# A graph network's first layer: the opening reordered, with ring reads between ScalarE's steps

## What was changed

It changes the order and the place of work in the opening, with the following parts:

- VectorE's fills of `zeros`, `g`, `fc1_all`, `w_post`, `w_nodes` and `w_tail` go from before the barrier on VectorE to behind it on GpSimd; the scaling of the weights and the split of `src` go behind the barrier too, the first after the two reductions, the second after the tables.
- The loads of `src_int` and `tile_first` go behind the barrier, between the first loads of node rows.
- ScalarE issues the read of unit 0 in the middle of block 1 and the others between later steps; the wrapped quads of unit 0 are read after pair 3.
- The first eight tiles may use units 0 and 1 only, so pair 0 waits for these two, and pair 4 for unit 2 also.
- Ranks run two blocks ahead of the loop instead of three.

```diff
+        RANK_LEAD = 2
...
             def _(sp):
-                sp.dma_start(v.src_int[:], t["src_cols"]).then_inc(first_loads, 16)
                 sp.dma_start(grid, ...).then_inc(grid_in, 16)
...
-                sp.dma_start(tile_first, t["dst_cols"][0:1, :].broadcast_to([P, TILES])).then_inc(firsts_in, 16)
...
             def _(dve):                              # before the barrier
                 for k in range(2):
                     for m in range(4):
                         dve.memset(alone[k][m][:], 0.0)
-                dve.memset(zeros[:], 0.0)
-                for k in range(2):
-                    dve.memset(g[k][:, 8:NB, S:D], 0.0)
-                dve.memset(fc1_all[:], 0.0)
-                dve.memset(v.w_post[:], 0.0)
-                dve.memset(v.w_nodes[:], 0.0)
-                dve.memset(v.w_tail[32:64, :], 0.0)
                 dve.memset(v.bucket[:, TILES:], 64.0)
                 dve.memset(v.held[0][:], 0.0)
-                dve.wait_ge(first_loads, 16 * 7)
-                dve.tensor_scalar(bucket_int, v.src_int[:], 7, None, ALU.logical_shift_right).then_inc(apart, 1)
-                dve.tensor_scalar(local_int, v.src_int[:], P - 1, None, ALU.bitwise_and).then_inc(apart, 1)
-                for weight, k in (...):
-                    dve.tensor_scalar(weight, weight, k, None, ALU.mult)
-                dve.wait_ge(apart, 2)
-                dve.tensor_copy(v.bucket[:, 0:TILES], bucket_int)
-                dve.tensor_copy(v.local[:], local_int)
...
-                for b in range(2):
-                    load_x(b)
+                load_x(0)
+                sp.dma_start(v.src_int[:], t["src_cols"]).then_inc(sources_in, 16)
+                load_x(1)
+                sp.dma_start(tile_first, t["dst_cols"][0:1, :].broadcast_to([P, TILES])).then_inc(firsts_in, 16)
                 load_x(2)
+                sp.wait_ge(apart, 4)
                 sp.wait_ge(tables_out, 32)
                 for batch in range(4):
                     load_batch(batch)
                 load_x(3)
+                sp.wait_ge(late_cleared, 5)
...
+                for k in range(2):                   # GpSimd
+                    if k:
+                        pool.wait_ge(g_cleared, k)
+                    pool.memset(g[k][:, 8:NB, S:D], 0.0).then_inc(g_cleared, 1)
                 pool.wait_ge(tables_ready, 1)
...
+                for n, cleared_now in enumerate((zeros[:], fc1_all[:], v.w_post[:], v.w_nodes[:], v.w_tail[32:64, :])):
+                    if n:
+                        pool.wait_ge(late_cleared, n)
+                    pool.memset(cleared_now, 0.0).then_inc(late_cleared, 1)
...
+                    if n == 0:                       # unit, TensorE
+                        pe.wait_ge(weights_scaled, 4)
...
                         for u in range(2):           # expand, TensorE
-                            pe.wait_ge(quads_in[u], 32 if u == 0 else 16)
-                    if k % 4 == 0:
+                            pe.wait_ge(quads_in[u], 16)
+                    if pair == 4:
+                        pe.wait_ge(quads_in[2], 16)
+                    if k % 4 == 0 and pair:
                         u = i * 2 + k // 4 + 2
+                        if u == RING - 1:
+                            pe.wait_ge(quads_in[0], 32)
...
-                        rank(i + LEAD)
+                        rank(i + RANK_LEAD)
...
                 for b in range(LEAD):
                     for j in range(PARTS6):
                         unit(b, j)
-                    rank(b)
+                    if b:
+                        rank(b - 1)
...
+                    if j == 0:                       # take_unit, ScalarE
+                        act.wait_ge(g_cleared, b % 2 + 1)
...
+                def load_wrap(u):
+                    quads = v.products.rearrange("(g n) (b c) -> (n b) g c", n=4, b=NB)
+                    act.dma_start(ring[:, RING_QUADS:, :], quads[:, u * UNIT:u * UNIT + WRAP, :]).then_inc(quads_in[0], 16)
...
+                    if pair == 1:                    # copy_pair, ScalarE
+                        load_unit(3)
                     if k % 4 == 3:
                         load_unit(i * 2 + k // 4 + 4)
+                    if pair == 3:
+                        load_wrap(0)
...
-                for b in range(LEAD):
-                    for j in range(PARTS6):
-                        take_unit(b, j)
-                    if b:
-                        load_unit(2 * b - 2)
-                        load_unit(2 * b - 1)
-                for batch in range(4):
+                for j in range(PARTS6):
+                    take_unit(0, j)
+                for j in range(PARTS6):
+                    take_unit(1, j)
+                    if j == 2:
+                        load_unit(0)
+                spread_features(0)
+                load_unit(1)
+                for j in range(PARTS6):
+                    take_unit(2, j)
+                for batch in range(1, 3):
                     spread_features(batch)
+                load_unit(2)
+                spread_features(3)
...
                     tables.step(dve.tensor_reduce(least, grid, AX.X, ALU.min))
-                    tables.link(dve.tensor_reduce(most, grid, AX.X, ALU.max))
+                    tables.step(dve.tensor_reduce(most, grid, AX.X, ALU.max))
+                    scale_weights()
+                    tables.settle()
...
+                    tables.step(dve.memset(highest[0:1, 0:8], float(2 * UNIT - WINDOW)))
...
                 positions()
                 nears()
+                buckets()
+                dve.wait_ge(apart, 4)
                 tally(0)
                 steps_down()
                 settle_places(0)
                 tally(1)
-                settle_places(1)
-                tally(2)
```

More of the change, by code:

```diff
@@ L292, in front_phase @@
         p_pair, p_node, p_unit, p_rank = bank[0:3], bank[3:5], bank[5:7], bank[7]
-        first_loads, filled, apart = sem("first_loads"), sem("filled"), sem("apart")
+        weights_in, sources_in, filled, apart = sem("weights_in"), sem("sources_in"), sem("filled"), sem("apart")
+        weights_scaled, g_cleared, late_cleared = sem("weights_scaled"), sem("g_cleared"), sem("late_cleared")
         x_in = [sem(f"x_in{k}") for k in range(2)]
@@ L355, in _ @@
             def _(act):
-                act.dma_start(wa[0:S, :], t["w1"]).then_inc(first_loads, 16)
-                act.dma_start(wb[0:S, :], t["w3"]).then_inc(first_loads, 16)
+                act.dma_start(wa[0:S, :], t["w1"]).then_inc(weights_in, 16)
+                act.dma_start(wb[0:S, :], t["w3"]).then_inc(weights_in, 16)
                 for i in range(2):
-                    act.dma_start(wa[64 + 32 * i:96 + 32 * i, :], t["w2"]).then_inc(first_loads, 16)
-                    act.dma_start(wb[64 + 32 * i:96 + 32 * i, :], t["w4"]).then_inc(first_loads, 16)
+                    act.dma_start(wa[64 + 32 * i:96 + 32 * i, :], t["w2"]).then_inc(weights_in, 16)
+                    act.dma_start(wb[64 + 32 * i:96 + 32 * i, :], t["w4"]).then_inc(weights_in, 16)
             @block.vector
@@ L366, in _ @@
                         dve.memset(alone[k][m][:], 0.0)
-                dve.memset(zeros[:], 0.0)
-                for k in range(2):
-                    dve.memset(g[k][:, 8:NB, S:D], 0.0)
-                dve.memset(fc1_all[:], 0.0)
-                dve.memset(v.w_post[:], 0.0)
-                dve.memset(v.w_nodes[:], 0.0)
-                dve.memset(v.w_tail[32:64, :], 0.0)
                 dve.memset(v.bucket[:, TILES:], 64.0)
                 dve.memset(v.held[0][:], 0.0)
-                dve.wait_ge(first_loads, 16 * 7)
-                dve.tensor_scalar(bucket_int, v.src_int[:], 7, None, ALU.logical_shift_right).then_inc(apart, 1)
-                dve.tensor_scalar(local_int, v.src_int[:], P - 1, None, ALU.bitwise_and).then_inc(apart, 1)
-                for weight, k in ((wa[0:S, :], K1), (wa[S:P, :], K2), (wb[0:S, :], K3), (wb[S:P, :], K4)):
-                    dve.tensor_scalar(weight, weight, k, None, ALU.mult)
-                dve.wait_ge(apart, 2)
-                dve.tensor_copy(v.bucket[:, 0:TILES], bucket_int)
-                dve.tensor_copy(v.local[:], local_int)
         late_loads = [(v.wm_t[:, 0, :], t["wm_t"][0:P, :]), (v.wm_t[0:32, 1, :], t["wm_t"][P:D, :]),
@@ L607, in load_unit @@
                     b, at = u // 2, u % RING * UNIT
+                    if u == RING:
+                        act.wait_ge(quads_in[0], 32)
                     act.wait_ge(g_out[b % 2], b // 2 * 16 + 16)
@@ L610, in load_unit @@
                     act.dma_start(ring[:, at:at + UNIT, :], quads[:, u * UNIT:u * UNIT + UNIT, :]).then_inc(quads_in[u % RING], 16)
-                    if u % RING == 0:
-                        act.dma_start(ring[:, RING_QUADS:, :], quads[:, u * UNIT:u * UNIT + WRAP, :]).then_inc(quads_in[0], 16)
+                    if u % RING == 0 and u:
+                        load_wrap(u)
```

(18 more changed lines are left out.)

## The program it belongs to

```python
def fctp_messages(x, e, W1, W2, W3, W4):
    xs, xv = _split(x, MUL0_N, MUL1_N)      # 64 scalars, 32 vectors of a node
    es, ev = _split(e, MUL0_E, MUL1_E)      # 8 scalars, 8 vectors of an edge
    s1 = jnp.einsum('ea,eb,abc->ec', xs, es, W1) * (1.0 / np.sqrt(MUL0_N * MUL0_E))
    s2 = jnp.einsum('eai,ebi,abc->ec', xv, ev, W2) * (1.0 / (np.sqrt(3.0) * np.sqrt(MUL1_N * MUL1_E)))
    v1 = jnp.einsum('ea,ebi,abc->eci', xs, ev, W3) * (1.0 / np.sqrt(MUL0_N * MUL1_E))
    v2 = jnp.einsum('eai,eb,abc->eci', xv, es, W4) * (1.0 / np.sqrt(MUL1_N * MUL0_E))
...
row, col = (edge_index[0], edge_index[1])
tp = fctp_messages(node_features[col], edge_attr_tensor, W1, W2, W3, W4)
messages = tp @ Wm + bm
agg = jax.ops.segment_sum(messages, row, num_segments=N_NODES)
upd = jnp.concatenate([node_features, agg], axis=-1) @ Wu + bu
return node_features + upd
```

## Where the time went without the edit

| what | before |
|---|---|
| median of 3 runs | 2670.34 us |
| the profiled execution | 2667.67 us, span 2665.9 us |
| TensorE / VectorE / ScalarE / GpSimd busy over the span | 91% / 71% / 42% / 59% |
| TensorE busy from 50 to 70 us | 5.71 us of 20 |
| first unit matmul (L492) | 17.03 us |
| the two reductions over the grid (L658, L659) | 13.75 us, 2.28 us and 2.27 us long |
| first build of one-hot operands (L807) | 65.41 us |
| third build of one-hot operands, for pairs 4 and 5 | 78.77 us |

### Its profile

How to read it: one execution, slowest core, us unless ns; L and a number is a source line. 1 busy time by engine, 2 the same in 40 slices (tenths; PEclk the granted TensorE clock), 3 DMA queues, 4 the chain that set the end, 5 groups by cost and what they waited for, 6 DMA issues and landing times. The chain is left out here.

```text
span 2665.9 us, 51473 instructions
## 1 busy us (share of the span) xinstructions
PE 2427.9 (91%) x15408; PEld 2135.8 (80%) x15408; DVE 1887.7 (71%) x5414; ACT 1111.3 (42%) x2570; POOL 1563.5 (59%) x1670
## 2 busy tenths in 40 slices
PE   4999999999999999996899996999999989999997
PEld 2777777777777777776899996888888889888886
DVE  6767766776677667763687776777777777777776
ACT  2666666666666666663122221222222222322222
POOL 0566666666666666666000002777777777777774
PEclk7999999999999999998999998999999999999998
DMA  6799999999888888983788785333333333333332
GB/s 221 263 330 304 313 331 320 319 310 328 293 288 294 292 287 290 294 291 103 280 291 282 275 288 164 102 84 87 85 102 84 88 97 89 87 86 100 86 87 64
DMA packets 416997, 558.63 MB, mean 210 GB/s; under 512 B 73393, under 2 KB 354848, under 8 KB 404133
## 3 DMA queue, kind: packets, MB, share of 16 engines
q10 hardware_dynamic: 217680, 262.22, 29.5%
q0 software_dynamic: 78640, 139.64, 17.7%
q1 hardware_dynamic: 120406, 153.35, 17.6%
HBM read 326.92 MB, written 228.11 MB: 208 GB/s over the span
## 5 line engine op out<-in xcount | busy, mean ns | idle before, releaser
L459 POOL DMA_INDIRECT placed<-message,slots_now x784 | 765.0, 976 | 461.8 <-ACT message L631 275.6
L1494 POOL DMA_INDIRECT f_y<-y_table,b_rec x782 | 758.2, 970 | 252.6 <-issue 178.9
L540 PEld LDWEIGHTS g_bank<-quad_ring,front_work 128*128 128x128 f32 x4704 | 660.6, 190 | 161.7 <-issue 159.2
L540 PE MATMUL g_bank<-quad_ring,front_work 128*128 x4704 | 734.3, 306 | 55.0 <-issue 50.3
L807 DVE SCALAR_TENSOR_TENSOR front_work<-g_bank,quarter_node,front_work 128x512 f32<-128x512 f32 x588 | 404.5, 744 | 136.8 <-issue 59.1
L1688 PE MATMUL e_bank<-f_msg,f_hot 128*126 128x160 f32 x1564 | 349.8, 305 | 36.6 <-DVE f_msg L1573 35.6
L620 ACT COPY front_work<-front_work 32x512 f32<-32x512 f32 x588 | 362.4, 616 | 19.2 <-issue 8.5
L1693 PE MATMUL e_bank<-f_msg,f_hot 128*126 128x160 f32 x1564 | 322.9, 309 | 35.7 <-DVE f_msg L1573 35.0
L1677 PE MATMUL e_bank<-fc,b_hidden 100*128 100x192 f32 x1564 | 321.7, 328 | 0.0
L1570 DVE TENSOR_TENSOR f_msg<-e_bank,f_y 128x256 f32<-128x256 f32 x391 | 165.0, 422 | 217.6 <-issue 186.2
L1774 ACT COPY block_sums<-e_bank 126x320 f32<-126x320 f32 x196 | 83.6, 426 | 551.7 <-PE e_bank L1688 538.5
(11 more groups left out here) (251 smaller groups left out, 3099.2 us busy)
## 6 DMA issues: line engine op xcount, KB each, us to landing
products<-g ACTq DMA_DIRECT2D x49, 2560.0 KB, 9.5
quad_ring<-products ACTq DMA_DIRECT2D x98, 1280.0 KB
big<-placed SPq DMA_DIRECT2D x49, 1458.0 KB, 7.0
b_lengths<-length_parts SPq DMA_DIRECT2D x294, 60.0 KB
placed<-zeros SPq DMA_DIRECT2D x24, 648.0 KB
front_work<-in_e_t SPq DMA_DIRECT2D x196, 64.0 KB
placed<-message,slots_now POOLq DMA_INDIRECT x784, 3.9
f_y<-y_table,b_rec POOLq DMA_INDIRECT x782, 2.5
```

The costliest lines, as they stand in the source:

```text
L459: pool.indirect_dma_start(v.placed[:, :], bass.IndirectOffsetOnAxis(slots_now[tile // SET % SLOT_SETS][:, tile % SET:tile % SET + 1], 0), ...
L540: pe.matmul(bank_now[:, n * D:n * D + D], spread[batch % SPREADS][:, j, q * P:q * P + P], ring[:, bass.ds(slot + j, 1), :].rearrange("p a ...
L1494: pool.indirect_dma_start(f_y[:, at, :], None, v.y_table[:, :], bass.IndirectOffsetOnAxis(b_rec[d % LOAD_RING][:, b % LOADED, 2 * c + n, 0 ...
```

## On the chip

The edit saved 0.87% of the run time.

| what | before | after |
|---|---|---|
| median | 2669.93 us (4 runs, 2668.51 to 2673.15) | 2646.32 us (4 runs, 2643.52 to 2649.56) |
| ratio after / before | | 0.9913, 95% interval 0.9900 to 0.9925 |
| profiled execution, span | 2667.67 us, 2665.9 us | 2649.56 us, 2647.8 us |
| TensorE busy from 50 to 70 us | 5.71 us of 20 | 18.52 us of 20 |
| first unit matmul | 17.03 us | 13.41 us |

The change takes 23.6 us off (the interval of the ratio is 20 to 27 us). The timeline of the opening after the change, with the columns of the earlier trace rows: start us, us, engine, line, operation, and in brackets how long the engine had been idle and what ended that.

What follows compares the result with a forecast made beforehand. In the opening a chain of waits, no engine, was taken as the limit. Pair 4 17 to 20 us sooner, less a microsecond or two for the lower clock, gave 17 us gained: 2653 us, range 2646 to 2662.

Steps and rivals of the forecast that it cites:

- The full DMA queue: ScalarE's issues between block steps and pair copies: three holds of 8.08 us, 24 against 17 gained, about 2677; slower 0.06.
- The barrier: Opening: fills and weights leave it, barrier at about 5.3 us; first unit near 11.3 us, 5.7 us earlier.
- The steps up to the loop: Opening: block 0 stored near 20.3 us, block 1 near 34, block 2 taken by about 44, first gather 47 to 50.
- The step that was mis-sized: Pair 4, waiting for units 2 and 3: 62 to 65 us instead of near 82, 17 to 20 us sooner.
- The deduction for the clock: Loop behind the opening: lead reaches the end nearly whole, less a microsecond or two for starts at the lower clock.

## Afterwards

### Why the prediction was right, and what it undersized

The prediction said 2653 us with a range of 2646 to 2662; measured were 2646.32 us against 2669.93, a gain of 23.6 us where 17 were forecast. Direction and mechanism held; the size was too small, and the measured time lies inside the range by 0.3 us only.

**The main cause.** The loop over pairs starts 22.0 us sooner, at 47.23 us instead of 69.21, and the loop behind it runs at nearly the same pace of TensorE (1123 matmuls in 200 us, 1125 before). Two changes had to come together for most of it: ScalarE spreads the first edge features early, with no issue that holds it ahead of them, and the first pairs need two ring units instead of three. An earlier barrier adds to it. In the kernel before, ScalarE stored three blocks and read five pieces of the ring before it spread the first edge features. One of these issues held it for 8.07 us, and a pair of them for 8.08 us (7.60 of it the second of the pair); VectorE waited 17.16 us for the features. The first hold also put off block 2, whose copies ScalarE began at 46.08 us, after 9.83 us of idling. And pair 0 waited for ring unit 2, which stands behind the store of the third block. With ScalarE's old order alone put back the first gather fell back to 60.92 us and 7.7 us of the gain were left. With only the use of unit 2 by the first pairs put back, the operands were ready as early as after the change, TensorE waited 12.21 us for that unit, the first gather came at 58.55 us, and 9.6 us of gain were left. Moving only the feature spreads ahead of the second long hold in the kernel before built the operands 6.1 us sooner, and made no clear difference in time (ratio 0.9996, 0.9981 to 1.0010): the gather then waited 4.99 us for unit 2's data. So the two prices lie side by side, and taking either away uncovers the other.

**The full DMA queue.** The prediction's strongest way to a slower kernel was that ScalarE's reads, now between its block steps, would be held three times for 8 us each. In the opening the reads of units took 0.37 to 0.44 us, and one store 1.25 us. What ScalarE does instead is wait 5.40 us for the first store to land, in the middle of block 1, which costs less. The Trainium skill's page "DMA: Bandwidth & Descriptors", section "Issuing engines are not separate DMA queues", says that the time to initiate a DMA is usually small relative to the DMA itself. This trace agrees for the reads after the change, and not for the two long issues before it. Those end within 0.2 us of the moment at which the 2,560 KB store ahead of them lands: at 45.23 and 62.62 us, with the stores issued at 36.29 and 54.15 us and landing 8.8 and 8.5 us later. Nothing in the program makes them wait for these stores; what in the queue does, no run shows.

**The barrier.** The prediction put the first unit at 11.3 us, after a barrier at 5.3, two reductions and the scaling. The barrier did come there, but VectorE waited 2.03 us for the second of the two loads that the reductions need, and the first unit started at 13.41: 3.6 us sooner than before instead of 5.7. With the old barrier put back alone the first gather came 4.4 us later and 12.6 us of the gain were left, so undoing it cost 11 us by the two ratios (0.9953 and 0.9913, each uncertain by 0.0012 to 0.0016), but 3.8 us at the last scatter of the loop in the traces of two chips (1241.4 and 1237.6 us); the whole spans of these traces differ by 7.8 us, and the rest of that lies behind the loop, in work that is the same in both. With the barrier alone put into the kernel before, 6.7 us were gained (3.7 to 9.6), though its first gather moved by 2.4 us only. That the barrier is worth something of itself is shown; whether about 4 us or 10, the runs leave open.

**The steps up to the loop.** Block 0's store was forecast near 20.3 us and went out at 22.25; block 1's near 34, measured 34.22; the end of block 2 near 44, measured 42.11. The first gather was forecast at 47 to 50, and started at 47.23; pair 4 at 62 to 65, and started at 62.94. The 2 us of the late first unit were made up by block 1's store: the first store landed in about 8.1 us (ScalarE went on at 30.35) instead of 8.8, and from there to the store of block 1 were 3.9 us, where 5 had been assumed. That these errors cancelled is luck; the order of the steps and their waits were right.

**The step that was mis-sized.** The prediction took pair 4 as the point that decides, 17 to 20 us sooner, took off a microsecond or two for starts at the lower clock, and came out at 17. Pair 4 started 20.3 us sooner, at 62.94 instead of 83.26; 82 had been assumed for before. The deduction for the clock forgot that the kernel before pays it as well: pair 0's first twelve matmuls took 3.56 us in both traces, at a granted clock of 0.50 (1.2 GHz), and 1.79 to 1.90 us a few pairs later at 1.00 (2.4 GHz). Pair 4 ran at the full clock in both. In a repeat on another chip it did not, and its twelve matmuls took 3.06 us instead of 1.89, so something like the deduction can occur in one execution; the medians of that repeat still gave the ratio 0.9910 (0.9913 at first). A lead of 23.6 us, the difference of the medians, stands at no point of the loop: in the two profiled executions it falls from 22.1 us at pair 0 to 16.9 at the last pair. Those two executions lie 5.5 us closer together than the medians, and the interval of the gain is 20 to 27 us, so where the 3.3 us above the 20.3 arise stays open.

**What was not in the prediction.** The rank of block 0 no longer stands between the units of blocks 0 and 1. With ScalarE's old order but the new ranks, block 1 was stored 6.1 us behind block 0, and with the old ranks and the early barrier 12.2 us behind it, where TensorE waited 3.67 us for VectorE's counts. In the kernel after block 1 is stored 12.0 us behind block 0 all the same, since ScalarE waits for the first store in between, so this is worth little there; that is argued from the rows, and the ranks alone were not tried.

### What to carry to other kernels

Where an engine both computes and issues large transfers, put the small step that others wait for ahead of the issue that can block, and look at what the next wait is before counting the gain: here the one of two waits that was taken away alone gave 1.6 us at the first gather and nothing clear in time, while each of the two cost 11 to 14 us at the first gather once the other was gone. If a loop's first steps can be limited to data that arrives first, the loop starts with that data, and a loop that is bound by one engine can carry most of the lead to its end (16.9 of 22.1 us here, in two traces). Read a lead of microseconds at several points of the loop, since two single executions can differ from the medians by as much as a quarter of it.

### What was not expected of the hardware

An issue from ScalarE can take as long as a transfer when a large store and a read stand ahead of it on its queue: 8.07, 7.07, 8.24 (a pair) and 8.03 us in the three openings with ScalarE's old order, and 0.37 to 0.44 us for a unit's read in the new one. Such issues are not gone from the loop: the read of the wrapped quads takes long again and again in both kernels, 6.38 us at 94.28 us and 7.50 at 215.43 before, 7.80 at 74.00 and 7.14 at 195.62 after.

```profile
73.60 0.37 ACTq L622 DMA_DIRECT2D quad_ring<-products  x1
...
74.00 7.80 ACTq L612 DMA_DIRECT2D quad_ring<-products  x1
```

This one stands right behind a read of 1,280 KB and a store of 2,560 KB that was issued at 70.94 us. It ends at 81.80 us, and the store lands at 81.5 (10.6 us after its issue), as with the two of the kernel before. When the read of unit 3 in the kernel before was asked for 4.7 us later, at 59.69 us, it took 3.17 us and ended at 62.86; the store ahead of it, issued at 54.39, landed 8.5 us later, at 62.9. In these rows such an issue lasts until the store ahead of it lands; why the queue holds it that long, no run shows.
